# Softmax denominators of an attention block by GpSimd pairs and TensorE sums alone, and the gating of the second MLP weight moved to VectorE

## The diff under test

In groups 0 to 2 all eight pairs are added by GpSimd and each is summed by TensorE; there are no quads. In the last group GpSimd adds the pairs 0, 2, 4 and 5; for the other eight steps TensorE sums the exponentials directly, just before their product with the values. VectorE adds no exponentials. After attention, the gate of the second weight, of its bias and the addition of the bias move from GpSimd to VectorE: the first slice ahead of the MLP loop, the others inside it. The halves and quarters of the weights' splitting stand in a new order.

```diff
-DVE_ADDS = {5: [("quad", 0, 0)], 7: [("quad", 0, 1)], 8: [("quad", 0, 2)], 9: [("quad", 0, 3)]}
-QUADS_BY_POOL = (1,)
-RUNNING = 6
-DVE_ADDS_LAST = {6: [("running", 1, j) for j in HEADS], 8: [("running", 2, j) for j in HEADS],
-                 9: [("pair", 3, j) for j in HEADS] + [("running", 3, j) for j in HEADS], 11: [("running", 4, j) for j in HEADS],
-                 12: [("running", 5, j) for j in HEADS], 15: [("pair", 7, j) for j in HEADS]}
+LAST_PAIRS = (0, 2, 4, 5)
+LAST_PAIR_AT = {0: 6, 2: 10, 4: 14, 5: 16}
+FIRST_DIRECT = 2
+def paired(s, p):
+    return s < LAST or p in LAST_PAIRS
...
 def sum_units(s):
-    if s == LAST:
-        return [(0, True), (RUNNING, False), (RUNNING + 1, True)]
-    units = []
...
+    return [(p, p % 2 == 1) for p in range(PAIRS)]
-SUMS_AT = {0: 10, 2: 12, 4: 15, 5: NKT + 1, 6: NKT + 1, 7: NKT + 2}
+SUMS_AT = {0: 5, 1: 7, 2: 9, 3: 11, 4: 13, 5: 15, 6: NKT + 1, 7: NKT + 2}
...
@@ TensorE
+            def direct_sums(kt):
+                if kt == FIRST_DIRECT:
+                    pe.wait_ge(den_copied, LAST)
+                for j in range(HG):
+                    last = nc.tensor.matmul(den_ps[j * HD:(j + 1) * HD, :], ones[:, :], prob[kt % RING][:, j, :],
+                                            start=(kt == FIRST_DIRECT), stop=(kt == NKT - 1))
+                if kt == NKT - 1:
+                    last.then_inc(sums_done, 1)
+            def values_last(kt):
+                pe.wait_ge(exp_done, HG * (NKT * LAST + kt + 1))
+                if not paired(LAST, kt // 2):
+                    direct_sums(kt)
+                values(LAST, kt)
...
-            values(LAST, NKT - 2)
-            values(LAST, NKT - 1)
-            for p, ends in sum_units(LAST):
-                if sums_at(LAST, p) >= NKT:
-                    key_sums(LAST, p, ends)
+            values_last(NKT - 2)
+            key_sums(LAST, LAST_PAIRS[-1], False)
+            values_last(NKT - 1)
...
@@ ScalarE
-            upper_a(0)
-            upper_a(1)
-            upper_a(2)
-            upper2(0)
-            upper_a(3)
+            for k in range(TT):
+                upper_a(k)
             upper_m(0)
             upper_m(1)
+            upper_m(2)
             upper1(1)
-            upper_m(2)
             upper_m(3)
+            upper2(0)
@@ VectorE (the three functions were GpSimd's)
+            def gate_w2(n):
+                dve.wait_ge(w2_loaded[n], 16)
+                nc.vector.tensor_tensor(w2_raw[n][:, :, :], w2_raw[n][:, :, :], gates[:, 1:2, :].to_broadcast([P, 4, D]), ALU.mult).then_inc(w2_gated, 1)
...
             residual(3)
             normalise_m(3)
-            quarter2(2)
+            split_m(1)
             split_m(2)
             split_m(3)
-            quarter1(0)
-            quarter1(1)
-            quarter1(2)
-            quarter1(3)
-            quarter2(3)
+            gate_w2(0)
+            for k in range(KT):
+                quarter1(k)
+            lower2(0)
             for f in range(FT):
...
+                if f < 12 and f % 4 == 0:
+                    gate_w2(f // 4 + 1)
                 if f in (4, 8):
                     lower1(f // 4 + 1)
                 if f % 4 == 2 and f < 12:
                     lower2(f // 4 + 1)
+                if f == 11:
+                    gate_b2()
+                if f >= 12:
+                    add_b2(f - 12)
```

More of the change, by code:

```diff
@@ L115 @@
 HEADS = range(HG)
-DVE_ADDS = {5: [("quad", 0, 0)], 7: [("quad", 0, 1)], 8: [("quad", 0, 2)], 9: [("quad", 0, 3)]}
-QUADS_BY_POOL = (1,)
-RUNNING = 6
-DVE_ADDS_LAST = {6: [("running", 1, j) for j in HEADS], 8: [("running", 2, j) for j in HEADS],
-                 9: [("pair", 3, j) for j in HEADS] + [("running", 3, j) for j in HEADS], 11: [("running", 4, j) for j in HEADS],
-                 12: [("running", 5, j) for j in HEADS], 15: [("pair", 7, j) for j in HEADS]}
-def dve_adds(s):
-    return DVE_ADDS_LAST if s == LAST else DVE_ADDS
+LAST_PAIRS = (0, 2, 4, 5)
[3 more added lines that the diff above has]
+    return s < LAST or p in LAST_PAIRS
 def maxima_in_step(s, kt):
@@ L138, in tile_at @@
     return pos - 1
[L141 to L154, removed]
-def sum_units(s):
-    if s == LAST:
-        return [(0, True), (RUNNING, False), (RUNNING + 1, True)]
-    units = []
[L162 to L167, removed]
-SUMS_AT = {0: 10, 2: 12, 4: 15, 5: NKT + 1, 6: NKT + 1, 7: NKT + 2}
-SUMS_AT_LAST = {0: NKT, 6: NKT, 7: NKT}
+def sum_units(s):
+    return [(p, p % 2 == 1) for p in range(PAIRS)]
+SUMS_AT = {0: 5, 1: 7, 2: 9, 3: 11, 4: 13, 5: 15, 6: NKT + 1, 7: NKT + 2}
 DEN_AT, RECIP_AT, NORM_AT = 3, 6, 10
 def pair_slot(s, p):
-    return p % 4 if s < LAST or p == 0 else 1 + (p - 1) % 3
+    return p % 4 if s < LAST else LAST_PAIRS.index(p)
 def all_summed(s):
-    return sum(ends for a in range(s + 1) for _, ends in sum_units(a))
-def sums_at(s, p):
-    return (SUMS_AT_LAST if s == LAST else SUMS_AT)[p]
+    return QUADS * (s + 1) if s < LAST else QUADS * LAST + 1
 def overlay(nc, ctx, name, *layouts):
@@ L321, in build @@
         s_full, exp_done, values_done, sums_done = sem("s_full"), sem("exp_done"), sem("values_done"), sem("sums_done")
-        pool_pairs, dve_pairs, pool_quads, dve_quads, running_sums = sem("pool_pairs"), sem("dve_pairs"), sem("pool_quads"), sem("dve_quads"), sem("running_sums")
+        pool_pairs = sem("pool_pairs")
         o_copied, den_copied, rec_done, norm_done = sem("o_copied"), sem("den_copied"), sem("rec_done"), sem("norm_done")
@@ L361, in pair_added @@
         def pair_added(s, p, j):
[L363 to L375, removed]
+            before = sum(paired(a, b) for a in range(NG) for b in range(PAIRS) if (a, b) < (s, p))
+            return pool_pairs, HG * before + j + 1
         def add_pair(engine, s, p, j):
[L379 to L382, removed]
+            n = PAIRS * s + pair_slot(s, p) if s == LAST else PAIRS * s + p
+            if j == 0 and n >= 4:
                 engine.wait_ge(sums_done, (n - 4) // 2 + 1)
@@ L385, in add_pair @@
             engine.tensor_tensor(pair[pair_slot(s, p)][:, j, :], prob[2 * p % RING][:, j, :], prob[(2 * p + 1) % RING][:, j, :],
[L386 to L403, removed]
+                                 ALU.add).then_inc(pool_pairs, 1)
         x_v = ins["x"].rearrange("(t p) d -> p t d", p=P)
@@ L535, in _ @@
             sp.wait_ge(values_done, NKT * NG)
-            sp.wait_ge(pool_pairs, pair_added(LAST, PAIRS - 2, HG - 1)[1])
-            sp.wait_ge(dve_pairs, pair_added(LAST, PAIRS - 1, HG - 1)[1])
+            sp.wait_ge(*pair_added(LAST, LAST_PAIRS[-1], HG - 1))
             for n in range(1, 4):
@@ L575, in _ @@
                 for p in range(PAIRS):
-                    if not by_dve(s, p):
+                    if paired(s, p):
                         for j in range(HG):
                             add_pair(pool, s, p, j)
[L579 to L587, removed]
             for k in range(TT):
                 rstds(NKT + k, k)
[L590 to L598, removed]
         @block.tensor
@@ L758, in key_sums @@
                     pe.wait_ge(den_copied, s)
[L759 to L762, removed]
+                pe.wait_ge(*pair_added(s, p, HG - 1))
                 for j in range(HG):
                     last = nc.tensor.matmul(den_ps[j * HD:(j + 1) * HD, :], ones[:, :], pair[pair_slot(s, p)][:, j, :],
-                                            start=(p == 0), stop=((p, ends) == sum_units(s)[-1]))
+                                            start=(s < LAST and p == 0), stop=(s < LAST and (p, ends) == sum_units(s)[-1]))
                 if ends:
                     last.then_inc(sums_done, 1)
+            def direct_sums(kt):
[11 more added lines that the diff above has]
+                values(LAST, kt)
             def proj(k, g):
@@ L793, in _ @@
                         if j == 0:
-                            if kt >= LAG:
+                            if kt >= LAG and s == LAST:
+                                values_last(kt - LAG)
+                                for p in LAST_PAIRS:
+                                    if LAST_PAIR_AT[p] == kt:
+                                        key_sums(s, p, False)
+                            elif kt >= LAG:
                                 values(s, kt - LAG)
@@ L797, in _ @@
                                 values(s - 1, NKT - LAG + kt)
-                    for p, ends in sum_units(s):
-                        if sums_at(s, p) == kt:
-                            key_sums(s, p, ends)
+                    if s < LAST:
+                        for p, ends in sum_units(s):
+                            if SUMS_AT[p] == kt:
+                                key_sums(s, p, ends)
                     if s >= 1:
                         for p, ends in sum_units(s - 1):
-                            if sums_at(s - 1, p) == NKT + kt:
+                            if SUMS_AT[p] == NKT + kt:
                                 key_sums(s - 1, p, ends)
@@ L983, in exponential @@
```

(36 more changed lines are left out.)

## The computation

```
ssg = silu(c) @ ada_w + ada_b          # six pieces of 512
h = layernorm(x) * (1 + msa_scale) + msa_shift      # with ln1_w, ln1_b
q, k, v = split(h @ qkv_w + qkv_b)     # 16 heads of 32
a = softmax(q k^T / sqrt(32)) v
x = x + msa_gate * (a @ proj_w + proj_b)
h = layernorm(x) * (1 + mlp_scale) + mlp_shift      # with ln2_w, ln2_b
h = gelu(h @ fc1_w + fc1_b) @ fc2_w + fc2_b         # 512 -> 2048 -> 512
x = x + mlp_gate * h
```

## Baseline

| | before |
|---|---|
| median of 3 runs | 542.46 us (540.5 to 542.46) |
| profiled execution: its time, its span | 542.18 us, 540.4 us |
| PE busy | 472.7 us (87%) |
| DVE busy | 382.9 us (71%) |
| ACT busy | 231.4 us (43%) |
| POOL busy | 239.0 us (44%) |

### Profiler output for the unedited kernel

How to read it: one execution, slowest core, us unless ns; L and a number is a source line. 1 busy time by engine, 2 the same in 40 slices (tenths; PEclk the granted TensorE clock), 3 DMA queues, 4 the chain that set the end, 5 groups by cost and what they waited for, 6 DMA issues and landing times.

```text
span 540.4 us, 6447 instructions; the slowest of 8 cores (528.1 to 540.4 us)
## 1 busy us (share of the span) xinstructions
PE 472.7 (87%) x2304; PEld 297.3 (55%) x2304; DVE 382.9 (71%) x568; ACT 231.4 (43%) x424; POOL 239.0 (44%) x172
## 2 busy tenths in 40 slices
PE   0588999999977899999999999997764965999997
PEld 0377787787755544444444444332221665788886
DVE  7557567878648688767977698389998899553313
ACT  1554414334101665656555665675550551423110
POOL 6310000000000488958886787989792188000000
PEclk9779899999989799999999999997785986999999
DMA  7938997751187022250532000160020940000002
GB/s 222 292 114 198 254 296 161 277 143 72 46 217 187 2 59 61 59 118 1 106 90 60 2 20 3 44 211 4 18 78 11 314 162 0 1 1 1 0 1 78
DMA packets 29016, 53.78 MB, mean 100 GB/s; under 512 B 2920, under 2 KB 2984, under 8 KB 28984
## 3 DMA queue, kind: packets, MB, share of 16 engines
q1 hardware_dynamic: 28984, 53.37, 35.1%
HBM read 41.72 MB, written 11.56 MB: 99 GB/s over the span
## 4 chain that ended last, share of the span: by engine, by line
PE 61%; DVE 24%; DMA 6%; issue 5%; POOL 3%; ACT 1%; SPq 0%; DVEq 0%; ACTq 0%
PE bank L676 12%; PE bank L634 10%; PE bank L742 9%; PE bank L868 8%; PE bank L751 7%; PE bank L854 6%; DVE mpart L1107 5%; PE bank L764 4%; DVE pair L403 3%; POOL pair L385 2%; DVE pair L393 2%; DMA k_dram<-st 2%; DVE h_lo L1289 2%; DMA qs<-mrow 1%; DMA ks<-k_dram 1%
## 5 line engine op out<-in xcount | busy, mean ns | idle before, releaser
L385 POOL TENSOR_TENSOR pair<-prob 128x512 f32<-128x512 f32 x120 | 170.2, 1450 | 88.8 <-ACT prob L985 66.4
L1107 DVE TENSOR_REDUCE mpart<-bank 128x1 f32<-128x512 f32 x256 | 163.6, 684 | 62.1 <-PE bank L634 61.1
L985 ACT ACTIVATE prob<-bank 128x512 f32<-128x512 f32 x256 | 136.5, 602 | 88.3 <-PE bank L742 78.2
L742 PE MATMUL bank<-qs,ks 97*128 97x512 f32 x256 | 106.2, 447 | 8.5 <-ACT prob L985 4.2
L634 PE MATMUL bank<-ks,qs 96*128 96x512 f32 x256 | 105.2, 419 | 8.0 <-DVE mpart L1107 4.0
L742 PEld LDWEIGHTS bank<-qs,ks 97*128 97x128 f32 x256 | 49.0, 197 | 85.1 <-ACT prob L985 68.2
L751 PE MATMUL bank<-prob,vs 128*32 128x512 f32 x512 | 71.0, 627 | 2.6 <-ACT prob L985 2.6
L564 POOL TENSOR_TENSOR rstd<-var_eps,minus_half 128x1 f32<-128x1 f32 x20 | 12.3, 613 | 121.3 <-DVE var_eps L1066 121.3
L634 PEld LDWEIGHTS bank<-ks,qs 96*128 96x128 f32 x256 | 49.3, 193 | 29.0 <-DVE mpart L1107 15.3
L1049 ACT ACTIVATE g<-bank,cols 128x512 f32<-128x512 f32 x16 | 11.0, 689 | 60.1 <-PE bank L854 57.9
L1353 DVE CAST g_hi<-g 128x512 fp32r<-128x512 f32 x16 | 6.8, 425 | 41.5 <-PE bank L868 41.5
(11 more groups left out here) (134 smaller groups left out, 768.4 us busy)
## 6 DMA issues: line engine op xcount, KB each, us to landing
ks<-k_dram SPq DMA_DIRECT2D x48, 256.0 KB, 7.3
k_dram<-st SPq DMA_DIRECT2D x16, 512.0 KB, 7.0
w_raw<-in_fc_w SPq DMA_DIRECT2D x8, 1024.0 KB, 10.8
ada<-in_ada_w SPq DMA_DIRECT2D x6, 1024.0 KB, 10.3
x_in<-in_x SPq DMA_DIRECT2D x8, 512.0 KB, 8.5
qs<-q_dram SPq DMA_DIRECT2D x12, 256.0 KB, 8.0
q_dram<-st SPq DMA_DIRECT2D x4, 512.0 KB, 8.5
wk_raw<-in_qkv_w SPq DMA_DIRECT2D x2, 512.0 KB, 13.6
```

What stands on the lines that cost most here:

```text
L385: engine.tensor_tensor(pair[pair_slot(s, p)][:, j, :], prob[2 * p % RING][:, j, :], prob[(2 * p + 1) % RING][:, j, :], ALU.add).then_inc(d ...
L742: nc.tensor.matmul(score_bank(n)[:, :], ks[s % 2][:, j, kt * P:(kt + 1) * P], qs[s % 3][:, j, :], start=True, stop=True).then_inc(s_full, 1)
L985: nc.scalar.activation(prob[kt % RING][:, j, :], score_bank(HG * n + j)[:, :], ACT.Exp, scale=SCALE).then_inc(exp_done, 1)
L1107: nc.vector.tensor_reduce(mpart[:, jq, c:c + 1], mx_ps[n % NBANK][:, :], AX_X, ALU.max).then_inc(mx_free, 1)
```

## Forecast, written ahead of the run

TensorE was taken to bound groups 0 to 2 and VectorE's running sums the last group; +7 - 24 - 9 = -26 us, perhaps 2 to 4 us more from the clock, gave 514 us, range 504 to 525.

## Timing with the edit

Run time went down by 3.3%.

The changed kernel takes 523.49 us (median, 522.92 to 524.77) against 541.8 us before: ratio 0.9668, 95% interval 0.964 to 0.9696. That is 18.3 us faster, inside the range that was forecast, and 9.5 us short of the 514 us given as likeliest.

What follows compares the result with a forecast made beforehand.

Steps and rivals of the forecast that it cites:

- Groups 0 to 2: more sum units: Attention stages of head groups 0 to 2, TensorE the limit: eight sum units for six in each add 6 to 8 us.
- Last group: Last head group's stage, 71 us: without VectorE's running sums in the path it takes 45 to 49 us, 22 to 26 less.
- the scores, which the forecast gave 15 us: Last head group: TensorE's scores were put at about 15 us of the 45 to 49 us stage.
- The terms for values (17 to 19 us) and sums (12.5 to 14): Last head group, TensorE: values take 17 to 19 us and 12 units of sums 12.5 to 14 us.
- VectorE's running sums set the end: Last head group: VectorE's running sums take 27.3 us beside GpSimd's pairs; TensorE idles 10.8 us for them before its last sums.
- Behind attention: Behind the projection: VectorE's chain shortens by about 12.5 us with GpSimd silent, net gain about 9 us.
- What came back: Behind the projection: 2.3 us for a gate on VectorE and perhaps 1 to 2 us waiting for first gelu tiles return.
- Clock: TensorE: a steadier clock, after 0.83 and 0.61 to 0.71 granted in stretches with gaps, may give 2 to 4 us more.
- The way to a slower kernel (549 us): Last group's exponentials still wait for GpSimd's pairs, VectorE's gates delay gelu: only 7 us added, 549 us; slower by over 0.5%: 0.03.

## Looking back

### Why the prediction was right in direction and 9.5 us too optimistic

**Main cause.** The kernel became 18.3 us faster (541.8 to 523.49) because TensorE no longer waits for VectorE and GpSimd in two places. In the last head group VectorE's additions went and half of GpSimd's: the stage fell from 71.85 to 53.3 us; before, TensorE idled 10.8 us ahead of its last sums alone, after, 0.6 us in the whole stage. Behind attention VectorE's instructions no longer stand beside GpSimd's gates: the stretch from the last group's denominators to the first fc2 matmul fell from 46.2 to 39.3 us. Two things cost a little: 5.2 us in groups 0 to 2, 1.5 us in the MLP loop. Each part alone gives about half: the attention part 1.9% (ratio 0.9814), the part behind it 1.95% (ratio 0.9805). Both intervals reach about 0.4% to either side, so the sum, 3.8%, isn't told apart from the whole's 3.3%. By stages the parts touch each other in two ways that nearly cancel: the part behind attention alone also took 4 us off the last group, which the attention part takes anyway, and the attention part alone lengthened the stretch behind it by 4.85 us, which the moved gates take away again.

The time lies 1.5 us inside the slow end of the range: the direction, and what limits the last group before and after, were right, and two terms of the sum, below, came out smaller than their forecast.

**Groups 0 to 2: more sum units, +6 to 8 us forecast.** Right in kind and a little high. The three groups grew by 5.2 us. With VectorE's and GpSimd's quads (sums of two pairs, so that TensorE sums six units for eight) put back there alone they took 166.2 us instead of 170.4, and the kernel 519.06 us. TensorE's work on the sums grew as forecast, from 14.5 to 22.4 us over these groups, but its idle time before the maxima's matmuls, about 4 us of waiting for VectorE, went away with the quads; the forecast named no such relief.

**Last group: -22 to -26 us forecast, -18.5 measured.** That TensorE would become the limit was right. Its work was mis-sized, and the term that was off is the scores, which the forecast gave 15 us. The kernel after, chain of waits, 350.6 to 404 us (shares, then start, us, what):

```profile
by line: PE bank L663 36.3%; PE bank L672 33.4%; PE bank L692 14.8%; PE bank L682 12.0%; ACT rec L941 2.2%; issue 2.0%; ACTq L924 0.2%; ACT prob L925 0.0%; ACT aT L929 0.0%
...
361.75 0.99 PE bank L682 x8
362.75 0.43 PE bank L663
363.18 0.99 PE bank L672 x8
...
377.02 0.99 PE bank L692 x8
378.01 0.86 PE bank L672 x8
378.87 1.13 PE bank L663 x4
```

Of the 53.3 us the scores (L663) take 19.3, the products with the values (L672) 17.8, the sums (L692, L682) 14.3, and the rest is waiting. The scores' 4.3 us over their forecast are most of the 5.5 us between the 24 in the middle of that forecast and the 18.5 measured. Four scores in a row take 1.13 us, and one between two units 0.43 us, where the forecast's 15 us are 0.23 us for each of 64. So each change between scores and a unit of values or sums costs about 0.1 us (an estimate from these three figures), and in every step of the stage TensorE changes from one to the other and back. The terms for values (17 to 19 us) and sums (12.5 to 14) came out near, by two errors that cancel: the forecast counted 16 and 12 units, but the stage holds 19 and 15 (152 and 120 records, 8 to a unit), since three of each are left over from group 2; and it priced a unit at 1.04 to 1.19 us, where one takes 0.86 to 1.00 us here. That was luck.

**The same step, its reason: "VectorE's running sums set the end".** Half the story. Cut to one column with every wait kept, they freed 9.8 us (62.05 us for the stage), not 18.5, and a one-column addition still took 1140 ns (median) where 145 ns is its shortest. With no addition on VectorE but all eight pairs on GpSimd, the stage again took 62.1 us, and TensorE and ScalarE waited for GpSimd's pairs (7.6 and 7.0 us). The last 8.8 us came from taking half of the exponentials past GpSimd, straight to TensorE. With the gates alone moved, the stage took 67.8 us: 4 us of it had been the first gate, beside which one running sum took 4.98 us instead of 0.68.

**Behind attention: -9 us net forecast, -6.9 in the stretch and +1.5 in the loop.** The mechanism was right. VectorE's fourth `xm` (a normalised tile) took 4.73 us and two `h_lo` (lower parts of the MLP's input) 9.95 us beside GpSimd's gates; after, they take 0.55 and 1.29 us, 12.8 us less. GpSimd in the kernel before, timeline, 434 to 452 us:

```profile
435.35 4.51 POOL L585 TENSOR_TENSOR w_raw<-w_raw,gates 128x2048 f32<-128x2048 f32 x1
...
441.23 9.91 POOL L585 TENSOR_TENSOR w_raw<-w_raw,gates 128x2048 f32<-128x2048 f32 x2
```

One gate covers the `xm` (435.41 us on), two gates the two `h_lo` (441.74 us on). With the gates alone put back on GpSimd in the kernel after, that stretch took 52.4 us instead of 39.3. What came back was undersized: 3.3 to 4.3 us were forecast, and it was 5.9 us in this stretch (12.8 less 6.9) and 1.5 in the loop. Not one gate on VectorE but two stand ahead of the first fc2 matmul, 2.3 us each. The second slice's gate stands ahead of the second gelu tile's split, ScalarE waits for it to copy the slice, and the third and fourth gelu come behind that copy. The kernel after, timeline, 428 to 452 us:

```profile
439.36 2.28 DVE L1252 TENSOR_TENSOR w_raw<-w_raw,gates 128x2048 f32<-128x2048 f32 x1
...
441.68 1.91 ACT L962 ACTIVATE w_hi<-w_raw 128x2048 fp32r<-128x2048 f32 x1 [1.45 <-DVE w_raw L1252]
...
443.50 1.25 ACT L987 ACTIVATE g<-bank,cols 128x512 f32<-128x512 f32 x2
...
444.43 0.47 PE L807 MATMUL bank<-w_hi,g_hi 128*128 128x512 f32 x1 [3.57 <-ACT g L987]
```

TensorE waits 3.57 us there, where the forecast allowed 1 to 2.

**Clock: 2 to 4 us of gain forecast, none found behind attention.** In the last group it did rise (1.00 granted from 380 to 400 us, 0.83 before), but that is inside the 18.5 us. Behind attention two gaps of TensorE were followed by stretches at the lower level. Windows of the kernel after: length, busy PE, PEld, DVE, ACT, POOL, granted clock, DMA:

```profile
422.00:428.00 6.00, 5.59 (x26) 5.62 (x27) 0.87 (x2) 0.79 (x1) 0.00 (x0) 0.50 1.00 361
428.00:437.00 9.00, 8.88 (x72) 8.68 (x71) 6.12 (x7) 5.32 (x7) 0.00 (x0) 0.98 0.04 17
438.00:444.00 6.00, 2.86 (x12) 2.02 (x12) 5.90 (x9) 3.32 (x4) 0.00 (x0) 1.00 0.00 0
444.00:449.00 5.00, 4.57 (x13) 3.65 (x14) 1.98 (x1) 2.56 (x3) 0.00 (x0) 0.66 0.01 3
```

TensorE had waited 3.65 us ahead of 422.41 and 3.57 us ahead of 444.43 us. At 0.50, the lower level of 1.2 GHz, 24 half-width matmuls took 5.26 us (422.41 to 427.67), with 0.21 us from start to start; at full clock they stand 0.12 us apart, 2.9 us in all. In the second place 12 fc2 matmuls took 4.38 us (444.43 to 448.81), the first four of them at full clock, against 2.72 us for 12 further on. These are 2.4 and 1.7 us, and the second covers the loop's +1.5: in the kernel before the loop ran at 1.00 from its start (463 to 500 us). The Trainium skill (TensorE: Matmul & The Clock Gate, "What's actually happening") describes the lower clock as the default that activity releases; the windows agree in that 0.50 and 0.66 stand in the stretches behind a wait and 0.98 under load. The kernel before had such stretches too (0.51 granted from 452 to 458 us). Over the whole span the mean granted clock rose from 0.939 to 0.964 (median of the cores), the last group's share included; what that alone is worth, no run shows.

**The way to a slower kernel (549 us): GpSimd's pairs hold up the last group, and the gates on VectorE hold up the gelu tiles.** Both effects exist. The first cost 8.8 us as long as all pairs were GpSimd's, but with half of them gone TensorE waited for none; the second cost 3.57 us, not the whole gain.

### What to carry to other kernels

Before giving GpSimd a side job with large SBUF operands, look at what VectorE does at that moment: here the cost landed in full on VectorE's instruction beside it, and shortening another stage moved the job onto a new victim. When an engine is to be relieved, size the new limit by all that runs in that stage, the leftovers of the stage before included, and take the prices from start-to-start distances in a stretch with the same mixture: the forecast had a score at 0.23 us, and in this mixture four took 1.13. An addition moved to TensorE pays only where TensorE isn't the limit: here it gained in the last group and lost in the three others.

### What the runs showed of the hardware

VectorE and GpSimd held each other up instruction by instruction, and not in proportion to the work. A VectorE addition of one column took 145 ns at best and 1140 ns in the median beside GpSimd's pairs; four of them filled 2.52 us beside two pairs of 2.49 us. A copy of 512 columns took 0.43 us alone and 3.59 and 4.53 us beside a GpSimd gate of 4.5 us; a `tensor_scalar` took 0.55 us alone and 4.72 us beside one. DMA was not the reason: from 440 to 450 us of the kernel before its share was 0.00, and two `h_lo` took 9.95 us there. GpSimd is slowed as well: with all pairs on it they took 1287 ns beside the maxima, 1285 ns (15 of them) with VectorE idle and 1613 ns in the mean of the last group, beside VectorE's late work. The Trainium skill (SBUF — State Buffer, "Who interferes with whom") has VectorE and GpSimd share one pair of ports, which an instruction keeps to its end while the other waits; the traces agree, in that four one-column additions take as long as the two pairs beside them.

Reductions from PSUM were not touched: the maxima (`tensor_reduce`) kept their mean beside busy GpSimd in both kernels, 684 to 686 ns over the whole run.

A change of shape on TensorE has a price: a score (128 output partitions) took 0.43 us between two units of 32-partition matmuls, and four in a row 1.13 us.
